# First expert layer: GpSimd's products start after the gate's weights, with a buffer for each activated tile

### What is the reference?

```python
def _gate(xf, gate_w, gate_b):
    scores = jax.nn.softmax(xf @ gate_w.T, axis=-1)      # 512 tokens x 16 experts
    orig = scores
    scores = scores + gate_b
    sg = scores.reshape(T, 4, 4)
    group_scores = jax.lax.top_k(sg, 2)[0].sum(-1)
    _, gidx = jax.lax.top_k(group_scores, 2)
    keep = jax.nn.one_hot(gidx, 4).sum(axis=1) > 0
    scores = jnp.where(keep[:, :, None], sg, -jnp.inf).reshape(T, 16)
    _, idx = jax.lax.top_k(scores, 2)
    return jnp.take_along_axis(orig, idx, axis=1), idx

combine = (jax.nn.one_hot(idx, 16) * weights[..., None]).sum(1)
h1 = jnp.einsum('td,edi->tei', xf, We1) + be1            # 16 experts x 64 hidden
h3 = jnp.einsum('td,edi->tei', xf, We3) + be3
h = jax.nn.silu(h1) * h3
yo = jnp.einsum('tei,eid->ted', h, We2) + be2
y = jnp.einsum('te,ted->td', combine, yo)
z = jax.nn.silu(xf @ ws1 + bs1) * (xf @ ws3 + bs3) @ ws2 + bs2
return (y + z).reshape(shape)
```

### Which lines change?

GpSimd waits for the end of the gate's chain (`gate.combed`) before its first product, and then makes the nine products one after the other. `s1` and `s3` have nine buffers each, so that ScalarE does not wait for GpSimd; `g[r]` is `s1[r]`, and the array `XM` is no longer used here. TensorE's 18 idle products are taken out. Its transposes of the parts come before the shared expert's projection; the turn of the weights for the bias product stands behind the second spreading product, and the bias product in the loop, at `r` = 4. VectorE adds `bs2` to `X` at the start of the stage, no longer behind the splits.

```diff
--- before.py
+++ after.py
@@ -2299,9 +2299,8 @@
             NP0 = E0 * INTER // P
 
             cp3, cp3_t, left = st.sb("cp3", [P, NJ, 96], BF16), st.sb("cp3_t", [96, SEQ], BF16), st.sb("left", [P, NJ, E0])
-            s1, s3 = st.sb("s1", [P, 2, SEQ]), st.sb("s3", [P, 2, SEQ])
-            own_g = st.sb("g", [P, NP0, SEQ])
-            g = [own_g[:, r, :] for r in range(NP0)] + [XM[:, :, :].rearrange("p j d -> p (j d)")]
+            s1, s3 = st.sb("s1", [P, NP0 + 1, SEQ]), st.sb("s3", [P, NP0 + 1, SEQ])
+            g = [s1[:, r, :] for r in range(NP0 + 1)]
             zeroed, pch, parted, parts_turned, parts_moved = (
                 st.sem(n) for n in ("zeroed", "pch", "parted", "parts_turned", "parts_moved"))
             hid, acted, multiplied, picked, weighed, down, ch = (
@@ -2314,8 +2313,8 @@
                     def project_down(r):
                         for j in range(NJ):
                             last = nc.tensor.matmul(PS[6][:, j * D:(j + 1) * D], g[r][:, j * P:(j + 1) * P],
-                                                    W("We2")[:, r * D:(r + 1) * D], start=(r == NP0 and j == 0), stop=False,
-                                                    skip_group_check=True)
+                                                    W("We2")[:, r * D:(r + 1) * D], start=(r == NP0 and j == 0),
+                                                    stop=(r == NP0 - 1 and j == NJ - 1), skip_group_check=True)
                         last.then_inc(down, 1)
 
                     gate.products(pe)
@@ -2325,42 +2324,38 @@
                         nc.tensor.matmul(PS[i % 2], W("We1")[:, r * P:(r + 1) * P], XT[:, :], start=True, stop=True)
                         nc.tensor.matmul(PS[2 + i % 2], W("We3")[:, r * P:(r + 1) * P], XT[:, :],
                                          start=True, stop=True).then_inc(hid, 1)
-                    pe.wait_ge(multiplied, 1)
-                    project_down(NP0)
-                    pe.wait_ge(gate.exped, 1)
-                    idle_products(PS[4], 10)
-                    pe.wait_ge(gate.combed, 1)
-                    idle_products(PS[4], 8)
                     pe.wait_ge(parted, 1)
                     for j in range(NJ):
                         last = nc.tensor.transpose(PS[7].bitcast(BF16)[0:96, j * P:(j + 1) * P], cp3[:, j, :], ident_b)
                     last.then_inc(parts_turned, 1)
+                    pe.wait_ge(multiplied, 1)
+                    project_down(NP0)
                     pe.wait_ge(parts_moved, 1)
-                    gate.turn(pe)
                     for r in range(NP0 + 2):
                         if r < NP0:
                             if r >= 2:
                                 pe.wait_ge(weighed, r - 1)
                             nc.tensor.matmul(PS[4 + r % 2], WBF("pick_e", 96)[:, r * P:(r + 1) * P], cp3_t[:, :],
                                              start=True, stop=True).then_inc(picked, 1)
+                        if r == 1:
+                            gate.turn(pe)
+                        if r == 4:
+                            pe.wait_ge(gate.moved, 1)
+                            for j in range(NJ):
+                                last = nc.tensor.matmul(PS[6][:, j * D:(j + 1) * D], comb_t[:, j * P:(j + 1) * P],
+                                                        W("be2", E0), start=False, stop=False, skip_group_check=True)
+                            last.then_inc(down, 1)
                         if r >= 2:
                             pe.wait_ge(weighed, r - 1)
                             project_down(r - 2)
-                    pe.wait_ge(gate.moved, 1)
-                    for j in range(NJ):
-                        last = nc.tensor.matmul(PS[6][:, j * D:(j + 1) * D], comb_t[:, j * P:(j + 1) * P],
-                                                W("be2", E0), start=False, stop=(j == NJ - 1), skip_group_check=True)
-                    last.then_inc(down, 1)
 
                 @block.scalar
                 def _(act):
                     gate.exponents(act)
                     for i, r in enumerate(order):
                         act.wait_ge(hid, i + 1)
-                        if i >= 2:
-                            act.wait_ge(multiplied, i - 1)
-                        nc.scalar.activation(s1[:, i % 2, :], PS[i % 2], ACT.Silu, bias=W("be1")[:, r:r + 1])
-                        nc.scalar.activation(s3[:, i % 2, :], PS[2 + i % 2], ACT.Identity,
+                        nc.scalar.activation(s1[:, r, :], PS[i % 2], ACT.Silu, bias=W("be1")[:, r:r + 1])
+                        nc.scalar.activation(s3[:, r, :], PS[2 + i % 2], ACT.Identity,
                                              bias=W("be3")[:, r:r + 1]).then_inc(acted, 1)
                     act.wait_ge(parts_turned, 1)
                     nc.scalar.copy(cp3_t[:, :], PS[7].bitcast(BF16)[0:96, 0:SEQ]).then_inc(parts_moved, 1)
@@ -2369,13 +2364,15 @@
                 @block.gpsimd
                 def _(pool):
                     nc.gpsimd.memset(cp3[:, :, :], 0.0).then_inc(zeroed, 1)
+                    pool.wait_ge(gate.combed, 1)
                     for i, r in enumerate(order):
                         pool.wait_ge(acted, i + 1)
-                        nc.gpsimd.tensor_tensor(g[r], s1[:, i % 2, :], s3[:, i % 2, :], ALU.mult).then_inc(multiplied, 1)
+                        nc.gpsimd.tensor_tensor(g[r], s1[:, r, :], s3[:, r, :], ALU.mult).then_inc(multiplied, 1)
 
                 @block.vector
                 def _(dve):
                     V = nc.vector
+                    V.tensor_tensor(X[:, :, :], X[:, :, :], bc(W("bs2").unsqueeze(1), [P, NJ, D]), ALU.add).then_inc(ch, 1)
                     for _ in gate.weights(dve):
                         pass
                     link = Chain(dve, pch)
@@ -2390,13 +2387,12 @@
                             link(V.tensor_tensor(left[:, :, :], src, part, ALU.subtract))
                             src = left[:, :, :]
                     ins.then_inc(parted, 1)
-                    link = Chain(dve, ch)
-                    link(V.tensor_tensor(X[:, :, :], X[:, :, :], bc(W("bs2").unsqueeze(1), [P, NJ, D]), ALU.add))
                     for r in range(NP0):
                         dve.wait_ge(multiplied, r + 2)
                         dve.wait_ge(picked, r + 1)
                         V.tensor_tensor(g[r], g[r], PS[4 + r % 2], ALU.mult).then_inc(weighed, 1)
                     dve.wait_ge(down, NP0 + 2)
+                    dve.wait_ge(ch, 1)
                     V.tensor_tensor(X[:, :, :], X[:, :, :], PS[6].rearrange(tiles, j=NJ), ALU.add)
```

### What did one profiled run look like?

One profiled execution on the slowest core, in us unless ns is written; L12 is line 12 of the kernel. 1 busy time (PEld: TensorE's weight loads), 2 busy tenths in 40 slices (PEclk: granted clock), 3 DMA queues, 4 the chain that ended last, 5 costly groups with the idle time before them and its releaser, 6 DMA issues. The chain is left out here.

```text
span 5375.2 us, 70831 instructions
## 1 busy us (share of the span) xinstructions
PE 4499.2 (84%) x22404; PEld 2208.3 (41%) x22502; DVE 3330.0 (62%) x7491; ACT 2666.8 (50%) x4966; POOL 1911.9 (36%) x2206
## 2 busy tenths in 40 slices
PE   4678887988879888898888988798887888889888
PEld 2134334443444434443344433454334443445344
DVE  5766755667556674666655666556765667464445
ACT  2255553556526554365543745445553556436453
POOL 2746520555106541175301852036520555110200
PEclk8889998999989999999989999899998999999789
DMA  3523210332104211042100421023210332101000
GB/s 126 158 72 110 76 53 1 105 96 71 41 3 136 79 61 35 3 161 65 57 28 25 159 63 53 13 67 116 75 50 5 100 99 71 40 3 56 1 28 7
DMA packets 166645, 345.29 MB, mean 64 GB/s; under 512 B 18000, under 2 KB 26704, under 8 KB 166240
## 3 DMA queue, kind: packets, MB, share of 16 engines
q1 hardware_dynamic: 166256, 340.54, 19.9%
HBM read 337.25 MB, written 3.21 MB: 63 GB/s over the span
## 5 line engine op out<-in xcount | busy, mean ns | idle before, releaser
L196 PE MATMUL BANKS<-WB 128*128 128x512 bf16 x1518 | 440.1, 439 | 191.1 <-DVE XN L441 45.0
L1939 ACT ACTIVATE heads_prob<-BANKS 128x512 f32<-128x512 f32 (+3 forms) x768 | 365.3, 519 | 193.3 <-PE BANKS L1834 188.8
L407 POOL TENSOR_TENSOR rstd<-rstd,WF 128x4 f32<-128x4 f32 x48 | 48.5, 1011 | 944.7 <-DVE rstd L428 944.7
L1207 DVE CUSTOM_DVE_ANT_0 attn_biased<-BANKS,attn_toep 128x512 f32<-128x512 f32 x384 | 257.8, 682 | 188.3 <-PE BANKS L1095 134.1
L782 POOL TENSOR_TENSOR heads_work<-heads_work,heads_c_all 128x512 f32<-128x512 f32 x192 | 243.7, 1270 | 293.6 <-DVE heads_work L817 293.0
L196 PEld LDWEIGHTS BANKS<-WB 128*128 128x128 bf16 x1616 | 168.8, 110 | 422.8 <-issue 215.4
L212 POOL TENSOR_TENSOR rstd<-rstd,WF 128x4 f32<-128x4 f32 x24 | 24.3, 1011 | 787.5 <-DVE rstd L230 787.5
L1304 PEld LDWEIGHTS BANKS<-last_x_w,last_x_a 128*128 128x128 f32 x1536 | 214.7, 205 | 175.1 <-ACT last_x_a L1344 91.7
L1977 DVE CUSTOM_DVE_ANT_0 BANKS<-BANKS,WF 128x384 f32<-128x384 f32 (+3 forms) x512 | 241.2, 510 | 70.4 <-PE BANKS L1834 67.8
L1304 PE MATMUL BANKS<-last_x_w,last_x_a 128*128 128x128 f32 x1536 | 222.3, 291 | 71.0 <-ACT last_x_a L1344 71.0
L1980 DVE TENSOR_REDUCE heads_nmax<-BANKS 128x1 f32<-128x512 f32 x384 | 244.2, 682 | 60.1 <-PE BANKS L1834 59.0
(11 more groups left out here) (913 smaller groups left out, 10921.5 us busy)
## 6 DMA issues: line engine op xcount, KB each, us to landing
heads_c_all<-bc_rows SPq DMA_DIRECT2D x192, 256.0 KB, 3.2
attn_toep<-bias_line SPq DMA_DIRECT2D x96, 448.0 KB, 4.6
XNM<-bc_rows SPq DMA_DIRECT2D x112, 256.0 KB, 3.1
XTM<-bc_rows SPq DMA_DIRECT2D x112, 256.0 KB, 3.5
XO<-bc_rows SPq DMA_DIRECT2D x112, 256.0 KB, 3.3
XN<-bc_rows SPq DMA_DIRECT2D x112, 256.0 KB, 3.2
heads_b_all<-bc_rows SPq DMA_DIRECT2D x96, 256.0 KB, 3.6
last_x_w<-in_w SPq DMA_DIRECT2D x48, 512.0 KB, 3.7
```

The source lines that it names most:

```text
L196: nc.tensor.matmul(bank, ident_b, bc(ident_b[:, 0:1], [P, SEQ]), start=True, stop=True)
L1207: V.tensor_tensor_reduce(biased[:, s % NS_, :], PS[s % NS_], toep[:, h % 4, c:c + SEQ], -1.0, BIG, ALU.add, ALU.min, nmax[:, s:s + 1]).the ...
L1939: nc.scalar.activation(prob[:, i % PR, lo:hi], bank("T", i)[:, lo:hi], ACT.Exp).then_inc(exped, 1)
```

### How fast was the old version?

| | |
|---|---|
| median of 3 runs | 5371.87 us (5360.46 to 5372.24) |
| the profiled execution | 5377.29 us, span 5375.2 us |
| granted TensorE clock, mean | 0.931 |
| busy share: TensorE, VectorE, ScalarE, GpSimd | 84%, 62%, 50%, 36% |
| the stage in the first layer loop, from its first gate product to its last addition | 316.7 to 352.5 us |
| 72 products of GpSimd in this stage (9 x 8) | 1258 to 2312 ns each |
| 64 weighings of VectorE (8 x 8) | 678 to 690 ns each |

### What was predicted before the run?

The prediction took the stage's start to be bound by the gate's chain on VectorE. Savings of 2.6 and 0.8 us, put at about 3.5 us a layer, gave 28 us in eight: 5344 us, range 5326 to 5362.

### Faster or slower?

Run time stayed within half a per cent, down by 0.31%.

The changed kernel takes 5355.67 us (median; 5342.8 to 5357.7) against 5371.33 us before (5360.46 to 5375.89): ratio 0.9969, 95% interval 0.9959 to 0.9979. That is 15.7 us less, with 28 forecast. The profiled execution took 5351.23 us, its span is 5349.4 us.

The account below looks back on a forecast made before the run.

Parts of the forecast that it names:

- the gate's chain on VectorE runs free of GpSimd's products: Six steps of the gate's chain lose 5.6 us beside products; with GpSimd waiting, weights end near 329.4 instead of 335.03.
- The splits give over half of it back: Five splitting steps beside nine unpaused products take 1.25 us each; parts ready near 335.6 instead of 338.2, 2.6 us earlier.
- The transposes come from behind the idle products: On TensorE, the transposes no longer stand behind idle products, which held them to 339.1; 0.8 us gained.
- That cancels: On TensorE, the shared projection (1.05 us) fills a 0.67 us wait, the turn of the weights the next gap.
- The weighings are not held by products: The weighings read PSUM, as a step elsewhere that stays at 662 to 693 ns, so no product should hold them.
- The strongest way to the other side: Products hold the first four weighings, 1.25 us each, 5.0 against 3.5 gained; 12 us more, 5384 us; slower given 0.04.
- What it saves comes off the time: The stage stands alone between two blocks, so its saving, about 3.5 us a layer, shortens the total: 28 us in eight.

### Why was the prediction right, and where a step of it missed?

The forecast was 28 us faster, 5344 us in a range of 5326 to 5362; the measured median is 5355.7, 15.7 us faster.

**The main cause: the gate's chain on VectorE runs free of GpSimd's products.** The forecast had this step right. The weights come 5.65 us earlier in each stage (17.21 to 11.56 us after the gate's first row maximum); 5.6 was forecast. With GpSimd's wait alone taken out again, the kernel took 5379.1 us, nothing gained, and a 1024-element comparison took 2.17 us again where the change has 1.23. With the wait kept and TensorE's program put back instead, the stages were 9.7 us shorter in eight than before; with TensorE's changed program as well, 19.6.
The section "Who interferes with whom" of the Trainium skill's page "SBUF — State Buffer" says that a VectorE step with two inputs in SBUF, and copies, casts and scalar steps in a two-port mode, contend for a port pair with a GpSimd step that reads SBUF, while reductions do not; "it's an exclusive lock". The trace agrees: comparisons and casts beside products take up to 1.1 us longer (2.29 for 1.22 before the change; 1.28 for 0.20 after it, beside products of 1.27), and the 1024-element reduction takes 1.22 us with products beside it and without.

**The splits give over half of it back: right.** The five steps that split the weights into three parts, beside the back-to-back products were put at 6.2 us; they took 6.30 (3.19 before), so the three parts are 2.54 us earlier, with 2.6 forecast. With the products held until the parts were ready, the splits took 0.2 us each, the stage 29.4 us instead of 32.3, and the kernel 5339.5 us. That is what the place of the wait costs.

**The transposes come from behind the idle products: right, the size a little low.** TensorE's transposes of the parts start 3.59 us earlier, 1.05 of it from this step; 0.8 was forecast. The rows of the kernel before give 1.1: the parts were ready at 338.22 us, and the first transpose started at 339.33, not at 339.1. (2.6 and 0.8 make 3.4, 27 us in eight; the forecast took 3.5 and 28.) With TensorE's program put back as before, they started 2.4 us later than with the change, and the stage took 33.5 us.

**"That cancels": this step failed.** The prediction let the moved projection and the moved turn of the weights cancel, and so put nothing on the stretch from the first transpose to the end of the stage. It took 14.39 us, 13.20 before. The forecast itself had TensorE through with the hidden products at 333.5 and the parts ready at 335.6, so it held an idle stretch of 2 us, just where idle products had been taken out, and put no price on it. TensorE was idle for 2.23 us, the granted clock fell to 0.50 for 3 us, and the projection took 2.02 us instead of 1.05. With nine idle products there the clock stayed at 1.00, the same stretch took 13.08 us and the stage 31.0: the low clock costs 1.3 us a stage, 10 us in eight. The order as such does cancel, within 0.12 us (13.08 beside 13.20).
On the Trainium skill's page "TensorE: Matmul & The Clock Gate", the section "What's actually happening" on the HAM clock gate says that "the default state is throttled, and activity releases the throttle". The trace agrees as far as it goes: clock 1.00 while TensorE worked, 0.50 from the transposes on, after 2.23 us of idleness.

**The weighings are not held by products: right.** VectorE's multiplications of the tiles by their weights keep 678 to 689 ns (678 to 690 before), with products beside the first of them. The strongest way to the other side, four weighings held for 1.25 us each, did not happen.

**"What it saves comes off the time": right only in size, not one for one.** The stages are 2.4 us shorter each (2.54 from the parts and 1.05 from the transposes, less 1.19 after them), 19.6 us in eight, and the program 15.7 us (11 to 22 by the interval). That fits, but it is no law here. With nine idle products ahead of the transposes the stages were 10.2 us shorter than with the change, and the kernel took as long, 5355.2 us. With TensorE's program put back, the stages were 9.7 us shorter than before, and the kernel took 5378.6 us, no less than before. The rests of the layers, the same instructions, take 606 to 616 us within one execution, the longer ones with more time at the lower clock; what sets that time stays open. So of the 12.3 us between forecast and result, 8.4 were lost inside the stages (28 less 19.6), less than the 10 us that the low clock cost there; the other 3.9, from 19.6 to 15.7, are within the interval.

### What carries over to other kernels?

Where GpSimd's products and VectorE's chain of small steps meet, a small step can wait for most of a product (here 1.1 us in steps of 0.2, beside products of 1.27); so hold the products until the whole chain has run, the splits behind the gate included, if nobody needs them before (here 16 us more). Where idle products of TensorE are taken out, reckon anew how long TensorE will stand there and at what clock it comes back. And where the rest of a program varies by 10 us from layer to layer, as here, read a gain of 1 us a stage in the stage's own offsets, as the total can lose or add as much elsewhere.

### What did the runs show that was not expected?

An idle stretch of 2.23 us was enough for 3 us at clock 0.50 in all eight stages, while idle stretches of 0.67 us in the kernel before, right behind the transposes, left it at 1.00. And when the stage in the kernel before ended 0.9 us later, 7.0 us in all, the whole kernel was 14.3 us slower (9 to 21 by the interval). The cause of the other 7 stays open: in that kernel's trace, of its fastest execution, the rests of the layers are 7.1 us shorter than before, not longer.
